# Reordered start of a four-layer graph network kernel: earlier sums of x2, a split first load, and VectorE work moved

**Profile.** How to read it: one execution, slowest core, us unless ns; L and a number is a source line. 1 busy time by engine, 2 the same in 40 slices (tenths; PEclk the granted TensorE clock), 3 DMA queues, 4 the chain that set the end, 5 groups by cost and what they waited for, 6 DMA issues and landing times.

```text
span 668.5 us, 17816 instructions
## 1 busy us (share of the span) xinstructions
PE 627.9 (94%) x7574; PEld 480.2 (72%) x7574; DVE 588.3 (88%) x1529; ACT 417.6 (62%) x723; POOL 73.5 (11%) x50
## 2 busy tenths in 40 slices
PE   8897769989999999999999999999999999889994
PEld 3454535769667986779667986779767996548894
DVE  7989999779898899989998898999998898989635
ACT  6969788254893659565792749556692759532522
POOL 0101210011001100021001100022001100020102
PEclk9998999989999999999999999999999999999998
DMA  8610000001000010002000020002000010000012
GB/s 344 241 64 1 1 1 1 1 2 33 1 2 1 23 44 1 2 1 66 1 1 2 2 65 1 2 1 65 2 2 1 3 34 1 1 1 2 2 33 64
DMA packets 12447, 18.76 MB, mean 28 GB/s; under 512 B 592, under 2 KB 9040, under 8 KB 12368
## 3 DMA queue, kind: packets, MB, share of 16 engines
q1 hardware_dynamic: 12368, 17.63, 7.8%
HBM read 13.44 MB, written 4.19 MB: 26 GB/s over the span
## 4 chain that ended last, share of the span: by engine, by line
PE 62%; DVE 26%; ACT 6%; issue 3%; POOL 1%; DMA 1%; ACTq 0%; DVEq 0%
PE r L1305 13%; PE r L1307 13%; PE r L1306 13%; DVE p_lo L896 5%; DVE att L891 5%; PE r L1353 4%; ACT att L399 3%; PE av L1463 2%; DVE stats L580 2%; PE av L1466 2%; PE av L1465 2%; PE r L1311 2%; PE m L1307 2%; PE m L1306 2%; PE m L1305 2%
## 5 line engine op out<-in xcount | busy, mean ns | idle before, releaser
L246 POOL TENSOR_TENSOR small<-small,minus_half 128x8 f32<-128x8 f32 (+1 forms) x40 | 69.1, 1731 | 583.1 <-DVE small L607 312.9
L891 DVE TENSOR_TENSOR att<-att,adjT 128x1024 f32<-128x1024 f32 x64 | 78.1, 1220 | 7.1 <-ACT att L401 7.0
L399 ACT ACTIVATE att<-r,coef 128x1024 f32<-128x1024 f32 x64 | 70.4, 1099 | 16.4 <-PE r L1307 15.8
L896 DVE SCALAR_TENSOR_TENSOR p_lo<-p_hi,att 128x1024 f16<-128x1024 f16 x64 | 78.0, 1219 | 0.0
L1305 PE MATMUL r<-xq,a_hi 128*128 128x128 f16 x448 | 76.0, 219 | 0.0
L1307 PE MATMUL r<-xq,a_lo 128*128 128x128 f16 x448 | 76.0, 219 | 0.0
L1306 PE MATMUL r<-xq,a_hi 128*128 128x128 f16 x448 | 76.0, 219 | 0.0
L1305 PE MATMUL r<-rs,a_hi 128*128 128x128 f16 x448 | 75.9, 220 | 0.0
L1307 PE MATMUL r<-rs,a_lo 128*128 128x128 f16 x448 | 75.8, 219 | 0.0
L1306 PE MATMUL r<-rs,a_hi 128*128 128x128 f16 x448 | 75.8, 219 | 0.0
L289 ACT ACTIVATE p_hi<-att 128x1024 f16<-128x1024 f32 x64 | 66.8, 1045 | 5.8 <-DVE att L891 5.8
(11 more groups left out here) (402 smaller groups left out, 2118.4 us busy)
## 6 DMA issues: line engine op xcount, KB each, us to landing
adjT<-in_adj_t SPq DMA_DIRECT2D x8, 512.0 KB, 7.8
x<-in_x SPq DMA_DIRECT2D x7, 512.0 KB, 5.0
out<-outb SPq DMA_DIRECT2D x7, 512.0 KB, 3.5
pq<-in_adj SPq DMA_DIRECT2D x2, 512.0 KB, 8.5
u<-in_adj SPq DMA_DIRECT2D x2, 512.0 KB, 9.0
tmp<-in_adj SPq DMA_DIRECT2D x2, 512.0 KB, 9.5
x2s<-in_adj SPq DMA_DIRECT2D x2, 512.0 KB, 9.2
outb<-in_x SPq DMA_DIRECT2D x1, 512.0 KB, 11.1
```

Of the source, the lines that this page charges most:

```text
L246: return nc.gpsimd.tensor_tensor(dst, src, minus_half[:, 0:src.shape[-1]], ALU.pow)
L399: nc.scalar.activation(att[:, s], dst[:], ACT.Tanh, scale=c_tanh).then_inc(S["th"], 1)
L891: tt(att[:, s], att[:, s], adjT[:, t, :], ALU.mult).then_inc(S["pm"], 1)
L896: stt(p_lo[:, s], p_hi[:, s], -LO_UP, att[:, s], ALU.mult, ALU.add).then_inc(S["pl"], 1)
```

**Starting point.**

| what | value |
|---|---|
| median of 3 runs | 669.12 us (669.0 to 670.5) |
| the profiled execution's own time | 670.57 us |
| its span | 668.5 us |
| PE busy | 627.9 us (94%) |
| DVE busy | 588.3 us (88%) |
| ACT busy | 417.6 us (62%) |
| chain that ended last, by engine | PE 62%, DVE 26%, ACT 6% |
| mean granted PE clock | 0.991 |

**Computes.**

```python
y = einsum('nm,bmf->bnf', adj, x) + x                       # layer 0
y = y @ w0 + b0;  x = ln(x + y / max(norm(y), 1e-12))
A = (x @ q) @ (x @ k).T / sqrt(128)                         # layer 1
A = exp(tanh(A / 8) * 8) * adj;  A = A / A.sum(-1)
x = ln(x + A @ x @ v)
res = si[:, :, None] + sj[:, None, :] + adj * w_r + g_b     # layer 2, si = x @ w_i, sj = x @ w_j
x = ln(x + einsum('bij,bjd->bid', res, x) @ w2 + b2)
h = cheb(adj, 3) @ x                                        # layer 3: I, L, 2 L L - I
x = ln(x + relu(sum_k h_k @ w3[k] + b3))
```

**Modification.**

- The first x is loaded in two transfers, and its maximum, high part and low part are worked by halves.
- Scale and split of the first weights stand behind the adjacency loop, with batch 1's maximum between them.
- The low part of the diagonal blocks (`d_lo`), ahead of `third_layer_weights` before, stands behind `y0_lo(1, 0)` and behind `g_lo(0)`.
- PE works batch 1's v product and first scores ahead of `attend(0, 6)`.
- The maximum of batch 2's x stands ahead of `row_sums(0)`.
- `sum_x2` and `sums_w2` of batch 0 write r0 instead of m7, ahead of `attend(1, 6)` and `attend(1, 7)`; DVE reads the sums ahead of the last `p_lo_part`, and the steps behind it change their order.

```diff
 @block.sync
-            sp.dma_start(x0[:], x[0]).then_inc(S["x_in"], 16)
+            for h in range(2):
+                sp.dma_start(x0[:, half_chunks(h)], x[0][:, half_chunks(h)]).then_inc(S[("x_a", "x_b")[h]], 16)
 @block.scalar
+            def first_x0_hi(h):
+                act.wait_ge(S["x_st"], 5)
+                copy(x0s[:, 0, half_chunks(h)], x0[:, half_chunks(h)], xinv[:]).then_inc(S["x_hi"], 1)
                 if c == 0:
-                    x0_hi(0)
+                    first_x0_hi(0)
+                    first_x0_hi(1)
 @block.vector
+            def first_x0_max():
+                for h in range(2):
+                    dve.wait_ge(S[("x_a", "x_b")[h]], 16)
+                    nc.vector.tensor_reduce(wmax[:, h:h + 1], x0[:, half_chunks(h)].rearrange("p c d -> p (c d)"), AX.X, ALU.max,
+                                            apply_absolute_value=True).then_inc(S["x_h"], 1)
+                dve.wait_ge(S["x_h"], 2)
+                tt(xmax[:], wmax[:, 0:1], wmax[:, 1:2], ALU.max).then_inc(S["x_max"], 1)
+            def first_x0_lo(h):
+                hc = half_chunks(h)
+                dve.wait_ge(S["x_hi"], h + 1)
+                stt(x0s[:, 1, hc], x0[:, hc], xinv[:], x0s[:, 0, hc], ALU.mult, ALU.subtract).then_inc(S["x_lo"], 1)
                 if c == 0:
-                    x0_lo(0)
+                    first_x0_lo(0)
+                    first_x0_lo(1)
                 if c == 2:
                     first_max()
-                if c == 4:
-                    weights_scale(0, slice(0, 3))
-                    first_coefs()
-                    weights_split(0)
+            def loop_lo(h):
+                split_lo(d_lo[:, half(h)], r0[:, half(h)], 1.0 / ADJ_UP, d_hi[:, half(h)], "dg", h + 1)
             def start():
+                weights_scale(0, slice(0, 3))
+                first_coefs()
+                x0_max(1)
+                weights_split(0)
                 rows = Rows(0)
                 rows.begin()
-                x0_max(1)
...
                 x0_lo(1)
-                for h in range(2):
-                    split_lo(d_lo[:, half(h)], r0[:, half(h)], 1.0 / ADJ_UP, d_hi[:, half(h)], "dg", h + 1)
                 third_layer_weights()
...
                 y0_lo(1, 0, m7[:])
+                loop_lo(0)
                 x1t_lo(0, r1)
                 wj_ch = gate_range()
                 g_lo(0, r2)
+                loop_lo(1)
                 y0_lo(1, 1, av[:, 2])
...
                 g_lo(1, r1)
                 p_lo_part(0, C - 1)
+                v_lo(1, r0)
                 row_scales()
-                v_lo(1, r0)
+                x0_max(2)
                 row_sums(0)
...
                 mask(1, 0)
-                x0_max(2)
                 mask(1, 1)
...
-                sj_low()
+                sj_low().then_inc(S["sj_l"], 1)
                 mask(1, 7)
                 p_lo_part(1, 6)
+                l2_ch = Count(dve, S["l2_c"], 0, L2_LINKS)
+                sums_read(0, r0)
+                sums(0)
                 p_lo_part(1, 7)
                 y2_lo(0, 0)
                 sj_step(sj_ch, 0, 2, False)
-                l2_ch = Count(dve, S["l2_c"], 0, L2_LINKS)
-                sums_read(0, m7)
-                sums(0)
+                sj_step(sj_ch, 0, 3)
                 x0_lo(2)
-                sj_step(sj_ch, 0, 3)
-                l2_read(l2_ch, 0, m7)
+                l2_read(l2_ch, 0, r0)
+                l2_rank_one(l2_ch, z_all, 0)
                 y2_lo(0, 1)
-                l2_rank_one(l2_ch, z_all, 0)
 @block.tensor
-            pe.wait_ge(S["x_lo"], 1)
             for c in range(C):
+                if c in (0, C // 2):
+                    pe.wait_ge(S["x_lo"], 1 + 2 * c // C)
...
                 v_product(0, r1)
                 pe.wait_ge(S["g_lo"], 2)
+                pe.wait_ge(S["dg_lo"], 2)
                 scores(0, 0)
...
                 g_product(1, r1)
-                attend(0, 6)
                 v_product(1, r0)
                 pe.wait_ge(S["g_lo"], 4)
                 scores(1, 0)
+                attend(0, 6)
                 attend(0, 7)
...
                 pe.wait_ge(S["th"], 2 * C)
+                pe.wait_ge(S["sj_l"], 1)
+                sum_x2(r0)
                 adj_x2_part(0, 4, r0)
                 adj_x2_part(0, 5, r0)
                 attend(1, 6)
+                sums_w2(r0, 0)
                 adj_x2_part(0, 6, r0)
-                pe.wait_ge(S["y2_lo"], 1)
-                sum_x2(m7)
                 attend(1, 7)
-                sums_w2(m7, 0)
                 adj_x2_part(0, 7, r0)
```

More of the change, by code:

```diff
@@ L163, in adj_resnorm @@
                  "dg_mm dg_hi dg_lo adj_hi adj_lo adj_up deg_ok sc_ok b3_ok "
-                 "norm_sq norm_r dis_ok x_max x_sum x_st x_hi x_lo "
+                 "norm_sq norm_r dis_ok x_a x_b x_h x_max x_sum x_st x_hi x_lo "
                  "y0_mm y0_hi y0_lo p0_mm e0_c e0 x1t_mm x1t_hi x1t_lo g_mm g_hi g_lo v_mm v_hi v_s v_lo "
@@ L641, in x0_max @@
                 else:
-                    dve.wait_ge(S["x_in"], 16 * max(b, 1))
+                    dve.wait_ge(S["x_in"], 16 * (b - 1))
                 nc.vector.tensor_reduce(xmax[:], x0_of(b)[:].rearrange("p c d -> p (c d)"), AX.X, ALU.max,
@@ L658, in x0_scales @@
                 ch.end()
+            def first_x0_lo(h):
+                hc = half_chunks(h)
+                dve.wait_ge(S["x_hi"], h + 1)
+                stt(x0s[:, 1, hc], x0[:, hc], xinv[:], x0s[:, 0, hc], ALU.mult, ALU.subtract).then_inc(S["x_lo"], 1)
             def x0_lo(b):
-                dve.wait_ge(S["x_hi"], b + 1)
+                dve.wait_ge(S["x_hi"], b + 2)
                 stt(x0s[:, 1], x0_of(b)[:], xinv[:], x0s[:, 0], ALU.mult, ALU.subtract).then_inc(S["x_lo"], 1)
@@ L665, in _ @@
             ts(ident_up[:], ident[:], ADJ_UP, None, ALU.mult).then_inc(S["iu_ok"], 1)
-            x0_max(0)
+            first_x0_max()
             x0_scale_read(0)
@@ L1477, in start @@
                 keep_busy(10)
-                pe.wait_ge(S["x_lo"], 2)
+                pe.wait_ge(S["x_lo"], 3)
                 adj_x0(0, 0, C, m7, 0, False)
@@ L1601, in back @@
                 if ahead:
-                    pe.wait_ge(S["x_lo"], i + 2)
+                    pe.wait_ge(S["x_lo"], i + 3)
                     adj_x0(0, 0, ahead)
@@ L1683, in _ @@
                     adj_x2_part(B - 1, part, r1)
-            pe.wait_ge(S["sj_l"], 1)
+            pe.wait_ge(S["sj_l"], 2)
             sum_x2(av[:, 2])
```

**Estimate beforehand.** Up to about 140 us VectorE and its waits set the chain, afterwards TensorE is busy without a break; 0.6 + 1.2 + 1.1 + 1.8 = 4.7 us, 669.1 to 664.4, stated as 664.6 us (662.3 to 667.3), expecting part given back.

**Outcome.** New time over old: 0.9951, so close to no change.

The changed kernel takes 666.15 us (median of 8 runs, 665.0 to 667.6) against 669.08 us of the kernel before timed beside it (8 runs, one of which took 1084.0 us and is left out of the ratio): 2.9 us less, a ratio of 0.9951 with a 95% interval of 0.9939 to 0.9962. The executions of the kernel before fall into two groups, near 669.0 and near 670.6 us, and the profiled one (670.57) is of the upper; the profiled one of the changed kernel took 665.81. So the spans, 668.5 and 663.7 us, differ by more than the medians, and the two traces are compared stretch by stretch.

The account below looks back on a forecast made before the run.

Parts of the forecast that it names:

- the two terms behind the start: Maximum of batch 2's x in a DVE wait, 1.1 us, and sums of x2 read ahead of the last p_lo, 1.8 us.
- The sums of x2: Read ahead of the last p_lo, they let DVE work through idle time; PE takes back its 135 to 140 us idling, 1.8 us.
- The maximum in DVE's wait for the last attention product: Batch 2's x maximum, 1.13 us at 87.95, moves ahead of batch 0's attention sums, where DVE waits: 1.1 us gained.
- Batch 1's first scores ahead of an attention product: Batch 1's scores on PE ahead of an attention product only fill or shift PE gaps: nothing counted.
- the earlier start of the first y0 low part: At the start, halves begin products about a microsecond earlier, but 2.9 us of moved work stands ahead: only 0.6 us gained.
- the diagonal split off the chain: The split, 1.20 us on the chain at 29.58, moves to where DVE waits for PE: 1.2 us gained.
- The strongest counter-case: TensorE waits for sj's low part and the sums, DVE gaps prove filled, half clock hits the TensorE-bound stage: 669.5 us.
- another microsecond: Around 135 to 140 us, granted clock 0.79: a shorter wait may keep the clock up, a possible microsecond, none counted.

**Why the prediction held in its range and failed in the start.**

The forecast was 664.6 us (662.3 to 667.3) by a sum of 4.7 us; measured were 666.15 us and 2.9 us. The range was wide enough to hold a start that gave 0.2 us instead of 1.8; the two terms behind the start came nearly as forecast. The main cause of the gain is the earlier sums of x2: moved alone, they shorten the stretch from the first residual to the gate layer's last step from 97.33 to 95.53 us, 1.80 us. The second is the maximum of batch 2's x, 0.92 us alone. A kernel with these two, the changed order of the scores, and the whole start as before took 666.14 us, as much as the changed kernel.

- The sums of x2, forecast 1.8 us: 1.80 us. The mechanism was as told: DVE's wait for them fell from 3.17 to 0.95 us, a new one of 0.55 us for TensorE's product with w2 came up behind it, and the layer normalisation came earlier. That the size was met to the hundredth is partly luck. The forecast took as its bound the 1.84 us that TensorE idled from 135 to 140 us, but that window cut off part of a wait of 2.5 us. From 120 to 150 us TensorE idled 2.66 us before, and 0.87 in the changed kernel and with the sums moved alone: 1.79 us were taken back, and a wait of 0.8 us is left.
- The maximum in DVE's wait for the last attention product, forecast 1.1 us: 0.92 us. The gap was 1.33 us and the maximum 1.13, but the low part of v, moved ahead of the row scales, waited 0.56 us for ACT instead of 0.15, and the row sums came 0.14 us later.
- Batch 1's first scores ahead of an attention product, forecast nothing: at most the remaining 0.22 us of the stretch. With the v product earlier, its low part no longer waits for ACT, the maximum ends at 83.4 us and DVE waits 0.41 us again, so nothing sticks out. This share was not measured alone.
- The first step that failed is the earlier start of the first y0 low part, forecast 0.6 us earlier than 21.86: it came 0.31 us later. The forecast had the halves let the products begin about a microsecond earlier, and put nothing for the second transfer of x. The first product began at 10.43 us instead of 9.72, and the transfer isn't free: the adjacency is queued behind it, the first chunk was ready for ACT at 7.07 us instead of 5.94, and every split behind it is late. With one transfer and all else as changed the product began at 9.47, the low part came at 21.08, 0.78 us ahead of the kernel before, and the kernel took 664.94 us, 1.2 us less than the changed one; with two transfers alone in the kernel before, the first chunk came at 7.47 us and the time was 0.8 us higher (interval -0.1 to 1.7). The halves did start the DVE earlier on x (maximum at 3.43 us instead of 4.68) and gave the PE its product nothing: the low part of x stands behind the split of the first adjacency chunk (9.39 behind 8.16).
- The second step that failed is the diagonal split off the chain, forecast 1.2 us: it was worth 0.5. The chain of the kernel before ran through DVE's 1.20 us of split, and beside it GpSimd's inverse root for the same residual took 2.61 us. It ended at 31.16, only 0.52 us ahead of the residual at 31.68, and so the trace of the kernel before could have shown the bound:

```profile
28.55 2.61 POOL L246 TENSOR_TENSOR small<-small,minus_half 128x8 f32<-128x8 f32 x1 [27.03 <-DVE small L948]
```

  With the split gone DVE waits 0.76 us for the root. Put back alone, it cost 0.47 us. At its new place it cost nothing, as forecast: the stretch from the residual to the gate layer's last step was 94.36 us with it put back and 94.37 without.
- These two together: 0.31 us lost at the low part and 0.5 won behind it leave 0.16 to 0.2 us of the 1.8 us forecast for the start.
- The strongest counter-case, PE waits behind the sums and a spell of half clock, did not come: PE reached the attention products in time, and the changed kernel's trace shows a granted clock of 1.00 from 130 to 150 us.
- The forecast left out another microsecond, in case the shorter wait keeps the clock up. The trace of the kernel before has a spell of half clock (granted clock 0.59 from 138 to 142 us) and that of the changed kernel has none. The 2.9 us hold none of this, since the median before, 669.08, lies with the executions near 669.0 and not near 670.6. But the clocks speak for such a gain beside it. The mean granted clock of an execution was 0.991 or less in 32 of 51 with the sums as before (the kernel before, with the maximum alone, with two transfers alone), and 0.992 or more in all 28 with the sums moved; the trace with the spell, whose rest behind 129 us is 1.6 us longer than in all others, has 0.991. So the earlier sums seem to do away with the spell as well, worth about 1.6 us where it would have come. It is not shown: this is the only trace of an execution at 0.991 or less, and the other two with the sums as before, at 0.994 and 0.993, have no spell at that place.

The Trainium skill says on the page "DMA: Bandwidth & Descriptors", section "Anatomy of one DMA — SWDGE (gpsimd) path", that a transfer issued by GpSimd has a fixed part of about 2.0 us beside the one that grows with its bytes; here SyncE issues. The trace agrees in kind: 512 KB took 3.9 us from issue to landing, 256 KB still 3.0 us (the median of the two). The transfers of the first 12 us, kernel before, then the changed one (the first two lines are the busy share and the rate of all DMA engines in 40 slices; the last one KB each and median us from issue to landing):

```profile
DMA  0000067579999998789989999989999999999999
GB/s 0 0 0 0 0 82 150 150 287 369 382 437 410 396 369 307 280 321 362 287 355 423 423 382 382 396 355 396 423 410 410 423 437 410 437 423 396 423 437 423
...
x<-in_x SPq DMA_DIRECT2D x1, 512.0 KB, 3.9
```

```profile
DMA  0000023999995698999899999999999999999999
GB/s 0 0 0 0 0 27 89 335 376 321 362 335 61 198 273 341 382 355 280 328 355 389 341 403 389 396 396 423 423 410 410 396 437 410 437 382 423 396 437 437
...
x<-in_x SPq DMA_DIRECT2D x2, 256.0 KB, 3.0
```

There is a hole at 3.6 to 4.2 us of the changed kernel (61 and 198 GB/s, where the kernel before moved 410 and 396). By then about as many bytes as x has were moved (an estimate from the rates: 0.55 MB), so it seems that x is in and the first adjacency chunk, issued at 1.65 instead of 1.18 us, hardly moves yet. The later issue explains 0.47 of the 1.13 us; what makes up the rest was not isolated.

**What to carry to other kernels.**

When work is moved off the chain, ask what other engine's result the same consumer waits for, and how long that one takes: the gain ends there (here at 0.5 of 1.2 us). A transfer split in two so that its first half can be used early can be paid by what is queued behind it (here 1.2 us); where the next thing in the queue feeds the longer line of work, try it in one. Idle time of a busy engine right behind a short dependent chain (here five small steps between two products) is a good place to look: ordering the short chain ahead gave 1.8 us. Read such idle time as the whole of a wait and not from a window with fixed ends, which cut this one from 2.5 to 1.84 us.

**What the runs showed of the hardware that was not expected.**

- GpSimd's inverse root over 128x8 took 2.54 to 2.61 us at 28.55, 57.17, 68.55 and 93.68 us of the kernel before, and 1.64 us at 36.33 and 1.64 to 1.67 at each place from 132.94 to 310 us. What makes the difference is open. At the longer time one such small operation held a whole layer's residual.
- Single executions lose about 1.5 us in two ways, both on TensorE at half rate. In the kernel before it was six matmuls at up to 0.43 us and slow transposes behind a wait from 135 to 138 us (1.16 us busy of 3.00). With the maximum alone it was filling matmuls at the very start that stayed at 0.43 us for longer (eleven in 3.66 us against 2.54), and so it was with two transfers alone (3.44) and with the diagonal split put back (3.55). At the first the granted clock read 0.59 from 138 to 142 us; at the second it read 1.00 although the matmuls ran at half rate, so there the length of a matmul tells more than that column. The Trainium skill's page "TensorE: Matmul & The Clock Gate", Part 1, gives 426.7 ns from start to start for 512 columns at 1.2 GHz and 215.7 ns at 2.4 GHz; the 0.43 and 0.22 us here agree.
- After such a start everything behind it was late by over a microsecond, though the filling matmuls compute nothing that is used: the engine ran its instructions in order, so the first product stood behind them (11.78 us instead of 9.72).
